# Mixture-of-experts decoder on one core: weight pairs loaded over free row-product blocks, row buffers in three slots, two 64-row down products in a new order

**Trace summary.** One profiled execution on the slowest core, in us unless ns is written; L12 is line 12 of the kernel. 1 busy time (PEld: TensorE's weight loads), 2 busy tenths in 40 slices (PEclk: granted clock), 3 DMA queues, 4 the chain that ended last, 5 costly groups with the idle time before them and its releaser, 6 DMA issues.

```text
span 803.2 us, 12084 instructions
## 1 busy us (share of the span) xinstructions
PE 706.9 (88%) x3232; PEld 520.5 (65%) x3233; DVE 477.3 (59%) x1137; ACT 342.9 (43%) x492; POOL 448.1 (56%) x579
## 2 busy tenths in 40 slices
PE   4999999898839999999719999999999989999555
PEld 4778778677627888888517666666655656666122
DVE  5455445466615666666558777777776657774006
ACT  4232232333613333333224666655555546664105
POOL 1020322315431666666666777868888788788405
PEclk9999999999959999999958999999999979999778
DMA  9950400405155334333578999999999999995796
GB/s 356 370 224 0 145 14 14 145 1 209 57 197 202 122 110 136 134 130 117 206 270 314 353 305 308 308 300 313 311 317 315 325 346 323 311 329 94 137 317 252
DMA packets 59633, 175.43 MB, mean 218 GB/s; under 512 B 7624, under 2 KB 8142, under 8 KB 58064
## 3 DMA queue, kind: packets, MB, share of 16 engines
q1 hardware_dynamic: 40336, 125.78, 43.4%
q0 software_dynamic: 19264, 49.24, 23.7%
HBM read 130.54 MB, written 46.17 MB: 220 GB/s over the span
## 4 chain that ended last, share of the span: by engine, by line
PE 43%; DMA 19%; issue 14%; POOL 11%; DVE 7%; ACT 3%; POOLq 1%; SPq 0%; DVEq 0%; ACTq 0%
PE pb L783 11%; PE pb L568 10%; DMA y_d<-obuf,idx 8%; DMA y_d<-x1row,idx 5%; PE pb L809 5%; PE pb L806 5%; PE pb L603 3%; DMA raw<-y_d 3%; PE pb L693 2%; PE pb L768 2%; POOL chosen_d L1464 1%; DMA par<-par_h 1%; PE pb L836 1%; POOL pw L1476 1%; POOL wgt L1518 1%
## 5 line engine op out<-in xcount | busy, mean ns | idle before, releaser
L568 PE MATMUL pb<-parts 128*128 128x512 f32 x576 | 139.3, 399 | 13.5 <-ACT parts L1277 10.0
L1537 POOL DMA_INDIRECT y_d<-obuf,idx x64 | 114.3, 1785 | 47.0 <-DMA y_d<-obuf,idx 20.2
L568 PEld LDWEIGHTS pb<-parts 128*128 128x128 f32 x576 | 108.9, 192 | 36.8 <-ACT parts L1277 9.7
L693 PE MATMUL pb<-parts,z_hi 128*128 x456 | 113.6, 405 | 3.8 <-issue 2.5
L693 PEld LDWEIGHTS pb<-parts,z_hi 128*128 128x128 f32 x456 | 86.2, 192 | 25.1 <-issue 6.4
L1367 ACT ACTIVATE obuf<-pb,wgt 128x512 f32<-128x512 f32 x64 | 44.0, 688 | 114.7 <-PE pb L809 60.9
L1509 POOL DMA_INDIRECT gateT<-x_d,idx x48 | 61.5, 1281 | 23.6 <-issue 17.4
L809 PE MATMUL pb<-wrest,hT 64*128 64x512 f32 x128 | 73.7, 657 | 0.0
L806 PE MATMUL pb<-raw,hT 128*128 128x512 f32 x128 | 72.2, 647 | 0.7 <-ACT hT L1354 0.7
L783 PE MATMUL pb<-parts,x_r 128*128 128x384 f32 x256 | 56.1, 341 | 0.0
L1066 DVE TENSOR_TENSOR parts<-raw,z_hi 128x1536 f32 (+1 forms) x16 | 28.4, 1778 | 39.7 <-ACT z_hi L1338 39.7
(11 more groups left out here) (181 smaller groups left out, 1437.3 us busy)
## 6 DMA issues: line engine op xcount, KB each, us to landing
raw<-wffn_h SPq DMA_DIRECT2D x64, 768.0 KB, 7.4
raw<-wffn_h SPq DMA_DIRECT2D x32, 512.0 KB, 6.5
raw<-blocks_h SPq DMA_DIRECT2D x8, 1024.0 KB, 6.5
wrest<-wffn_h SPq DMA_DIRECT2D x32, 256.0 KB, 7.2
raw<-y_d SPq DMA_DIRECT2D x16, 512.0 KB, 6.3
xs_d<-z_raw SPq DMA_DIRECT2D x1, 4902.0 KB, 29.8
ubuf<-xs_d SPq DMA_DIRECT2D x19, 258.0 KB, 2.7
yT<-xs_d SPq DMA_DIRECT2D x19, 256.0 KB, 2.9
```

Source lines behind the costliest of these rows:

```text
L568: last = nc.tensor.matmul(bank[:, :], w[wp][:, k, m * P:(m + 1) * P], parts[:, bass.ds((b % 2) * BLOCK + xp + k * S, S)], start=(n + k == ...
L693: last = nc.tensor.matmul(bank[:, :], rows[xp][:, k * P:(k + 1) * P], parts[:, bass.ds(e * BLOCK + wp + k * D, D)], start=(n + k == 0), st ...
L1537: O.indirect_dma_start(y_d[y], bass.IndirectOffsetOnAxis(idx4[:, u, s:s + 1], 0), obuf[:, u % 2, s, :], None, bounds_check=T + P - 1, oob_ ...
```

**Timings so far.**

| | before |
|---|---|
| time, median of 3 | 812.9 us |
| the profiled execution's own time | 805.01 us |
| its span | 803.2 us |
| PE, DVE, ACT, POOL busy | 88%, 59%, 43%, 56% |
| DMA, mean | 218 GB/s, 175.43 MB |
| pair weights, pieces of one pair | 768 + 768 + 512 + 256 KB |

**Task.**

```python
# x: 4 x 512 x 512 floats, 2048 rows ("tokens") of 512
x = _layernorm(x + recurrence_with_gate(x))      # Wq, Wv, Wg, Wo: 512 x 512
# second layer: the row's token id picks one of 4 contexts C (512 x 512)
y = (silu(x @ C.T) * (x @ C.T)) @ C.T
x = _layernorm(x + y)
# third layer: 64 experts, each row goes to the 8 of largest logits, at most 128 rows each
w, sel = jax.lax.top_k(softmax(x @ gate_w.T), 8)
h = silu(inp @ wg) * (inp @ wu)                  # 128 x 512 by 512 x 192, for each expert
out = h @ wd                                     # 128 x 192 by 192 x 512
x = _layernorm(x + sum of w * out over the 8 experts)
```

**Change tried.** Four things are changed. (1) Pairs 2 to 5 are each loaded when the second product of tile 15, 16, 17 and 18 is done, into the place of the context block that no later tile reads, each piece behind the landing of the piece two ahead. (2) The row buffers `x2e`, `idx2` and `mk` turn through three slots, so a slot's scatters have a tile more before it is written again, and the loop takes six tiles at a turn. (3) The two products over 128 hidden rows of a pair are issued first, then the two over 64 rows, which lie on partitions 0 to 63 and 64 to 127. (4) In the last stage the reads of `ysum` from the fifth on wait for the one four before them. `load_up`, `load_down` and `load_rest` are the helpers of the kernel before.

```diff
@@ block.sync
-            load_residual(NS - 1, 0)
-
-            sp.wait_ge(dn_done, NS)
-            load_pair(2)
-            load_pair(3)
-
-            for par_ in range(2):
-                sp.wait_ge(scatm[par_], 16 * tiles2[par_])
-            sp.dma_start(chosen[:, :, :], chosen_d.rearrange("(p t) e -> p t e", t=NT)).then_inc(chosen_l, 16)
-            for q in range(U, RING):
-                if q > U:
-                    sp.wait_ge(tok_made, U)
-                for s in range(2):
-                    sp.wait_ge(wgu_l[q % U][s], 16)
-                sp.wait_ge(wd_l[q % U], 16)
-                sp.wait_ge(wr_l[q % U], 16)
-                load_pair(q)
-
+            def up_landed(q, s):
+                sp.wait_ge(wgu_l[q % U][s], 16 * (q // U + 1))
+
+            def down_landed(q):
+                sp.wait_ge(wd_l[q % U], 16 * (q // U + 1))
+                sp.wait_ge(wr_l[q % U], 16 * (q // U + 1))
...
+            for e in range(XE):
+                q = e + 2
+                sp.wait_ge(dn_done, NT + e)
+                if q >= U:
+                    up_landed(q - U, 0)
+                    up_landed(q - U, 1)
+                    down_landed(q - U)
+                up_landed(q - 1, 1)
+                load_up(q, q % U, 0)
+                down_landed(q - 1)
+                load_up(q, q % U, 1)
+                if e == 0:
+                    load_residual(NS - 1, 0)
+                up_landed(q, 0)
+                if q == RING - 1:
+                    for o in range(3):
+                        sp.wait_ge(scatm[o], 16 * tiles2[o])
+                    sp.dma_start(chosen[:, :, :], chosen_d.rearrange("(p t) e -> p t e", t=NT)).then_inc(chosen_l, 16)
+                load_down(q, q % U)
+                load_rest(q, q % U)
...
             for g in range(NT // 2):
+                if g >= NT // 4:
+                    y_landed(sp, 2 * g - NT // 2)
                 sp.dma_start(ysum[:, 2 * g:2 * g + 2, :],
-                             y_d[0][2 * g * P:2 * (g + 1) * P, :].rearrange("(n p) d -> p n d", p=P)).then_inc(y_l[g], 16)
+                             y_d[0][2 * g * P:2 * (g + 1) * P, :].rearrange("(n p) d -> p n d", p=P)).then_inc(y_l[g % (NT // 4)], 16)
@@ block.tensor, pair()
                 for s in range(2):
                     nc.tensor.matmul(PB[5 + s][:, :], hT[:, s * P:(s + 1) * P], weights_at(raw, q, 2 * WUP + s * D, D),
                                      start=True, stop=False)
+                for s in range(2):
                     h0, h1 = s * FR, (s + 1) * FR
                     nc.tensor.matmul(PB[5 + s][:, :], hT[h0:h1, 2 * P:3 * P], wrest[h0:h1, rest_at(r)],
                                      start=False, stop=True).then_inc(dn3_done, 1)
@@ block.vector, tile(); the same on ScalarE and GpSimd
-                    o = slot2(t - 1, 1 - par_)
-                    if o < 2:
-                        wait_past(dve, scat2[o], 16 * pturn)
-                        wait_past(dve, scaty[o], 16 * pturn)
-                        wait_past(dve, scatm[o], 16 * pturn)
+                    o = slot(n - 1)
+                    wait_past(dve, scat2[o], 16 * uses(i, n - 1))
+                    wait_past(dve, scaty[o], 16 * uses(i, n - 1))
+                    wait_past(dve, scatm[o], 16 * uses(i, n - 1))
@@ helpers
+        def slot(n):
+            return n % 3
+
+        def uses(i, n):
+            return 2 * i + n // 3
+        def y_landed(eng, t):
+            eng.wait_ge(y_l[t // 2 % (NT // 4)], 16 * (t // (NT // 2) + 1))
```

More of the change, by code:

```diff
@@ L52 @@
 RAW = max(RING * WRING, NB * BLOCK)
-assert S == D and XE == 4 and XE * BLOCK <= (RING - 2) * WRING
+assert S == D and XE == 4 and XE * BLOCK <= (RING - 2) * WRING and BLOCK == WRING and NS == NT + XE - 1 and RING == XE + 2
 NEG = -3.0e38
@@ L303, in decoder_kernel @@
         lg_made, dd_made, pw_made, w_made, id2_made = sem("lg_made"), sem("dd_made"), sem("pw_made"), sem("w_made"), sem("id2_made")
-        scat2, scaty = sems("scat2_", 2), sems("scaty_", 2)
-        mk_made, scatm = sem("mk_made"), sems("scatm_", 2)
+        scat2, scaty = sems("scat2_", 3), sems("scaty_", 3)
+        mk_made, scatm = sem("mk_made"), sems("scatm_", 3)
         chosen_l, msk_made, cnt_done, nT_made, tin_done, lists_made = (
@@ L319, in decoder_kernel @@
         added = sems("added", 2)
-        y_l, yo_l, stored = sems("y_l", NT // 2), sems("yo_l", 2), sem("stored")
+        y_l, yo_l, stored = sems("y_l", NT // 4), sems("yo_l", 2), sem("stored")
         stF_made, sum_done = sem("stF_made"), sem("sum_done")
         ysum_made, mvF_made, rstF_made, yn3_made = sem("ysum_made"), sem("mvF_made"), sem("rstF_made"), sem("yn3_made")
-        def slot2(t, par_):
-            return 2 if isinstance(t, int) and t == NS - 1 else par_
-        tiles2 = [(NS + 1 - par_) // 2 for par_ in range(2)]
+        def slot(n):
+            return n % 3
+        def uses(i, n):
+            return 2 * i + n // 3
+        tiles2 = [(NS + 2 - o) // 3 for o in range(3)]
+        LOOP2 = range(4, 10)
+        assert 4 + 2 * len(LOOP2) == NT
         def bank_n(front, j):
@@ L701, in tile_up, with tile @@
                 last.then_inc(up_done, 1)
-            def tile(t, par_, turn):
-                static = isinstance(t, int)
+            def tile(i, n):
+                static = isinstance(i, int)
+                t, par_, turn = 6 * i + n, n % 2, 3 * i + n // 2
                 if not static or t < NS:
@@ L726, in tile @@
                     for k in range(KD):
-                        last = nc.tensor.transpose(PB[2][:, k * P:(k + 1) * P], x2e[:, slot2(t - 1, 1 - par_), k * P:(k + 1) * P], ident)
+                        last = nc.tensor.transpose(PB[2][:, k * P:(k + 1) * P], x2e[:, slot(n - 1), k * P:(k + 1) * P], ident)
                     last.then_inc(tr_done, 1)
@@ L734, in _ @@
             tile_in(1, 1, 0)
[L735 to L742, removed]
+            for n in range(4):
+                tile(0, n)
+            with pe.Fori(0, 2) as i:
+                for n in LOOP2:
+                    tile(i, n)
+            for n in range(NT, NS + 2):
+                tile(0, n)
             pe.wait_ge(msk_made, 1)
@@ L834, in _ @@
             for t in range(PT):
-                pe.wait_ge(y_l[t // 2], 16)
+                y_landed(pe, t)
                 nc.tensor.matmul(PB[t][:, :], ident, ysum[:, t, :], start=False, stop=True).then_inc(sum_done, 1)
@@ L1012, in residual, with tile @@
                 V.bn_aggr(mv2[:, :], st2[:, :]).then_inc(mv2_made, 1)
-            def tile(t, par_, turn, pturn):
-                static = isinstance(t, int)
+            def tile(i, n):
+                static = isinstance(i, int)
+                t, par_, turn = 6 * i + n, n % 2, 3 * i + n // 2
                 ch.clear()
@@ L1021, in tile @@
                 if not static or 1 <= t <= NS:
-                    o = slot2(t - 1, 1 - par_)
-                    if o < 2:
-                        wait_past(dve, scat2[o], 16 * pturn)
-                        wait_past(dve, scaty[o], 16 * pturn)
-                        wait_past(dve, scatm[o], 16 * pturn)
+                    o = slot(n - 1)
+                    wait_past(dve, scat2[o], 16 * uses(i, n - 1))
+                    wait_past(dve, scaty[o], 16 * uses(i, n - 1))
+                    wait_past(dve, scatm[o], 16 * uses(i, n - 1))
                     V.tensor_copy(idx2[:, o, :], xr[:, 1 - par_, D:D + 2]).then_inc(id2_made, 1)
                 if not static or t >= 2:
-                    o = slot2(t - 2, par_)
+                    o = slot(n - 2)
                     dve.wait_ge(rt_done, t - 1)
@@ L1047, in tile @@
                     ch.then(V.tensor_reduce(ssum[:, :], pw8[:, :], AX.X, ALU.add))
-                    V.reciprocal(x2e[:, slot2(t - 2, par_), D + E:D + E + 1], ssum[:, :]).then_inc(w_made, 1)
+                    V.reciprocal(x2e[:, slot(n - 2), D + E:D + E + 1], ssum[:, :]).then_inc(w_made, 1)
                 if not static or t < NS - 1:
@@ L1053, in _ @@
             gated(0)
[L1054 to L1061, removed]
+            for n in range(4):
+                tile(0, n)
+            with dve.Fori(0, 2) as i:
+                for n in LOOP2:
+                    tile(i, n)
+            for n in range(NT, NS + 2):
+                tile(0, n)
             def w_low(q, u, s):
@@ L1189, in _ @@
                 if t < NT and not on_pe(t):
-                    dve.wait_ge(y_l[t // 2], 16)
+                    y_landed(dve, t)
                     V.tensor_tensor(ysum[:, t, :], ysum[:, t, :], yodd[:, t, :], ALU.add).then_inc(ysum_made, 1)
@@ L1301, in silu, with tile @@
                 A.activation(sil, PB[3][:, :], ACT.Silu).then_inc(s_made, 1)
-            def tile(t, par_, pturn):
-                static = isinstance(t, int)
+            def tile(i, n):
+                static = isinstance(i, int)
+                t = 6 * i + n
                 if not static or t + 1 < NS:
@@ L1311, in tile @@
```

(55 more changed lines are left out.)

**Estimate beforehand.** It took TensorE and the DMA transfers as side-by-side limits of the pair stage; 7.6 us from earlier weights plus 8 us at the end, about 16 us, gave 798 us, range 786 to 809.

**After the run.** Run time went up by 1.2%.

The changed kernel takes 817.27 us (median of 4 runs, 813.67 to 818.35), the kernel before beside it 812.45 us: a ratio of 1.0122, 95% interval 1.0069 to 1.0175. Timed once more beside the experiments it was 1.0112 (1.0065 to 1.0159). It is slower by 1.1% to 1.2%.

The account below looks back on a forecast made before the run.

Parts of the forecast that it names:

- The two 64-row products overlap: Expert-pair stage: the two products, about 1.06 us each, run together, so a pair falls from 9.75 to about 8.7 us.
- The transfers keep the faster pairs back: Expert-pair stage: the DMA engines cannot follow the faster pairs, so the 34 us over 32 pairs is not gained.
- DMA share 1.02, 309 GB/s: Expert-pair stage, 460 to 500 us, kernel before: read as DMA engines just as full as TensorE, which never rests there.
- the starved TensorE from 620 to 660 us: Pair stage, kernel before: TensorE busy 37.40 of 40 us with transfers at 1.03, read as already starving a little.
- The backlog at the end is worked off faster, 8 us: End of the pair stage, transfers at 0.81 and 219 GB/s: faster pairs let full transfers give back 8 us of 40.
- One pair's weights landed earlier are worth 7.6 us: Before the pair stage: pair 5 lands before the first pair is computed, taking 7.6 us off the saturated stretch.
- the lead: While tiles run: pair 2's weights start some 17 us earlier than 393 us; worth one pair's weights, 7.6 us.
- The third slot counted 0: Row-product stage: the third row buffer relieves scatter waits, but TensorE is about full there, so 0 us gained.
- the collision with the early weights: Row-product stage: early weight loads meet row loads and scatters; the third row buffer should absorb this.
- The strongest other side: Last tiles and pair stage: weights delay row loads and scatters, TensorE's clock falls; 822 us if lead lost; slower 0.06.

**Why the prediction was wrong.**

The forecast was 798 us, in a range of 786 to 809, with 0.86 on faster. The kernel became slower, 817.3 us. The main cause that no gain came: the pair stage was not bound by TensorE and the transfers but by GpSimd's serial queue (two gathers, two additions and four tiny operations for each pair), so that taking work off TensorE could bring nothing. The number that shows it: leaving two 128 x 1 operations of each pair out of GpSimd's stream made the changed kernel 3.8% faster than itself (ratio to the kernel before 0.973, against 1.011), and the kernel before 2.0% faster, while loading 480 KB less of each pair's 2304 KB of weights (256 KB less for the first six pairs) made the changed kernel only 0.8% faster (1.0028). On top of a gain that could not come there were two small new costs, which together are the whole loss: the new order of the products (0.3% when put alone into the kernel before, 0.8% when taken back) and the late load of the experts that each row chose (0.8% when moved forward); with both taken back the ratio was 0.9992. The intervals reach 0.4% to 0.5% either way, so the share of each is rough.

**The two 64-row products overlap: right.** Their four matmuls take 1.13 us, where two took 1.12 before, and an unhindered pair takes 8.5 us instead of 9.75 (the forecast had 8.7). The Trainium skill, in "TensorE: Matmul & The Clock Gate", section "Part 3: Packing small matmuls — row/col tiling", says that products on distinct row groups run at the same time in the array; the trace agrees.

**The transfers keep the faster pairs back: wrong limit.** I read "DMA share 1.02, 309 GB/s" as a wall, and took the starved TensorE from 620 to 660 us as its sign. What TensorE waited for there were gathered rows, and those come late when GpSimd issues them late. A DMA share of 1.02 did not mean that no more would fit: without the exponential on GpSimd the kernel before moved 325 GB/s over the same 240 us at 1.04, and its TensorE never waited in them. The trace had the sign: the chain from 560 to 660 us ran mostly over the landings of additions (36.4%) and GpSimd's own work, and GpSimd had 190.8 busy us in 240, in an in-order queue with 0.3 us or more of idle time before most of its gathers and additions.

**The backlog at the end is worked off faster, 8 us: wrong.** The forecast counted 8 us for the end of the pair stage, where the transfers had room. They did have it, but the last weights are issued at 712.48 us after (714.25 before) and TensorE's last pair begins at 758.76 (746.94 before). TensorE was behind because GpSimd was. The last pair shows it: ScalarE's scaling of a result waits for GpSimd's weight of the row (3.54 us), the next one for the landing of an addition (1.49 us), the transposed hidden values wait behind them on ScalarE, TensorE idles 3.96 us and then runs at half speed (granted clock 0.50 from 758 to 764 us). Timeline of the changed kernel:

```profile
754.60 0.54 POOL L1539 TENSOR_TENSOR wgt<-ebase,yT 128x1 f32<-128x1 f32 x1
755.22 0.19 POOL L1540 TENSOR_TENSOR wgt<-wgt,yT 128x1 f32<-128x1 f32 x1
755.46 0.69 ACT L1387 ACTIVATE obuf<-pb,wgt 128x512 f32<-128x512 f32 x1 [3.54 <-POOL wgt L1540]
...
757.64 0.69 ACT L1387 ACTIVATE obuf<-pb,wgt 128x512 f32<-128x512 f32 x1 [1.49 <-DMA y_d<-obuf,idx]
758.22 0.48 ACT L1374 ACTIVATE hT<-pb 128x384 f32<-128x384 f32 x1
```

**One pair's weights landed earlier are worth 7.6 us: wrong.** The weights did start early (pair 2's at 373.78 us, before at 393.01), but the lead filled the ring, and then SyncE had nothing to load for 21.3 us, until the first gate product was done. From 420 to 460 us the kernel moved 244 GB/s instead of 328 (268 in a second profile). The last weights left the queue at 712 us instead of 714. With the early weights, the three slots and the paced last reads alone (choices loaded first, old order) the kernel took 806.85 us, ratio 0.9992 with an interval of 0.9950 to 1.0035: nothing that can be measured.

**The third slot counted 0: no gain came in the total, for another reason than the forecast's.** It was to absorb the collision with the early weights. In the profiles the last choices are sent off some 4 us earlier (401.40 us, before 405.60). But their load now stood behind the landing of pair 5's first piece in SyncE's queue and went at 410.45 us, and the first operation on them came at 416.25 us (before at 411.90). With the load ahead of pair 5's pieces the kernel took 809.58 us, ratio 1.0034. Not all of the delay belongs to the place in the queue: in a second profile of the unchanged order of loads that operation came at 413.02 us, with the load moved forward at 411.41. The forecast had not followed that queue at all.

**The strongest other side: the direction came, not the way.** I had named delayed row loads and a falling clock, for 822 us. The tiles' last choices left some 4 us earlier, not later. The clock between 480 and 720 us is 0.97 after and 0.98 before; TensorE waited more, but its speed was nearly the same.

**Why the new order costs rather than brings nothing.** Put alone into the kernel before, it took the time to 810.83 us, ratio 1.0033 (1.0010 to 1.0056). The profile gives the cost a likely place: GpSimd's busy time for a pair grows: 190.8 us in 240 at a period of 10.33 us is 8.2 us a pair, 195.6 at 10.56 (order alone) is 8.6, and so in the changed kernel (194.8, 8.6); with the old order and the choices first it is 8.2 again (192.5 at 10.26). About as much is found in one operation, the exponential. The changed kernel's timeline, with a VectorE subtraction of 1.75 us beside it:

```profile
601.65 1.75 DVE L1087 TENSOR_TENSOR parts<-raw,z_lo 128x1536 f32 x1
602.25 1.59 POOL L1539 TENSOR_TENSOR wgt<-ebase,gateT 128x1 f32<-128x1 f32 x1
603.92 0.18 POOL L1540 TENSOR_TENSOR wgt<-wgt,gateT 128x1 f32<-128x1 f32 x1
604.09 0.54 POOL L1539 TENSOR_TENSOR wgt<-ebase,gateT 128x1 f32<-128x1 f32 x1
```

The exponential takes 0.54 us alone and 1.59 us when that subtraction runs: it ends 0.4 us behind it. Over the 240 us, 9 of 46 exponentials met such a subtraction before (mean 1.67 us, the others 0.56), 18 of 46 with the new order alone (1.67 and 0.58) and 15 of 44 after (1.64 and 0.57). The Trainium skill, in "Advanced Engine Details and Errata", section "VectorE Performance Modes", says that VectorE's second port to the on-chip memory is shared with GpSimd, so that GpSimd's instructions and VectorE's two-port ones hold each other up. The trace agrees that a VectorE instruction holds GpSimd up here (0.57 us became 1.64); whether this subtraction does it by that port, no run shows. That the new order shifts the two engines onto each other, and that this is its cost, is argued from these counts; no run took the meeting away and kept the order. The count isn't set by the order alone either: in an execution of 822.0 us of the changed kernel with the old order 15 of 44 exponentials met a subtraction.

**What to carry to other kernels.**

Before work is taken off an engine that looks full, write down for each in-order queue the whole of its time for one turn of the loop, issue time and tiny instructions with it: here TensorE had 9.75 us and GpSimd 10.3 with its issue time and short waits, at a busy share of only 80%. The quickest proof of such a limit is to leave one small operation out of the suspected queue; here that was worth 2% to 4%, more than the change itself. When loads are moved up, look at what stands behind them in the same queue, and ask whether the ring will only be full sooner.

**What the runs showed of the hardware that was not expected.**

- A 128 x 1 operation of GpSimd took 0.54 to 0.66 us by itself and, in the changed kernel, 1.59 to 2.15 us when it began while a 128 x 1536 subtraction of VectorE ran. GpSimd's gathers stretched too: one that began at 598.68 us, 0.56 us behind the start of such a subtraction, took 2.18 us, the next one 1.05. In the changed kernel between 480 and 720 us, all 14 exponentials that began while such a subtraction ran ended 0.41 to 0.44 us behind it, whether 1.15 or 1.74 us of it were left, the 6 additions that did so ended 1.44 to 1.46 us behind it, and 23 of 25 gathers 0.92 to 1.00 us behind it. They were held until the subtraction ended, not slowed in part. The other two gathers began 0.01 us behind the subtraction's start and took 1.11 us, so they were not held.
- Two products over 64 rows on different halves of the array cost the time of one: 1.13 us for both, where each took 1.12 us before, with a product over 128 rows between them.
- A DMA share of 1.02 was no ceiling: in the kernel before the same share went with 309 GB/s (460 to 500 us) and 318 GB/s (480 to 720 us), and without the exponential 325 GB/s came with 1.04.
- The last pair's four 128-row matmuls took 3.78 us behind an idle time of 3.96 us of TensorE, twice the 1.88 us of the pair before (751.39 us), at a granted clock of 0.50, the lower of the two levels.
